# Two graph layers on eight cores: three more own units in the last block, four tiles kept from there, six read twice instead of ten

## The chip, the cores and the metric

The kernel runs as one program on the 8 NeuronCores of one Trainium2 chip. Each core works on its own eighth of the nodes, and no core waits for another. The time is in device microseconds and is that of the slowest core. PE is TensorE, DVE is VectorE, ACT is ScalarE, POOL is GpSimd and SP is SyncE.

## The reference, cut to what matters

```python
# x: 10000 x 128, adj: 10000 x 10000 (fp32)
h = item_feat @ W_item.T + b_item
x = layernorm(x + relu(adj @ h + x @ W_user.T + b_user))          # first layer
msg = x @ W + B
weights = where(adj < 1, exp(-(1/adj - 1)**2 / (2*0.5*0.5)), 0)   # MU = CUTOFF = 1, SIGMA = 0.5
x = layernorm(x + weights @ msg)                                  # second layer
```

## The kernel before

**Who computes what.** A core owns 1250 nodes. The second layer needs the messages of all 10000 nodes, so each core computes the first layer for every node, and the second layer only for its own ones. The nodes are cut into 79 tiles of up to 128: tiles 0 to 63 (full tiles of others' nodes), 64 to 68 (the rest of them, the last with 46 rows) and 69 to 78 (the own nodes).

**Blocks and units.** The first layer goes through the target nodes in 9 blocks: eight of 1024 columns and a last one of 558. Within a block the sum over the 79 source tiles streams through PE in units of two tiles (three in the last block, 128x1674). Among these stand 79 *own units*, one for each source tile, 128x1250: the adjacency from one source tile to the core's own nodes. An own unit serves both layers: it is multiplied for the first, and the weights of the second are made from it. All in all there are 427 units, numbered x.

**A unit's way.** SP loads it into one of seven `raw` buffers (L507) once PE has finished unit x - 7. ACT rounds it into `high` (L649), which has three buffers, so that it waits for PE to have finished unit x - 3. DVE makes the rest, `low` (L812). PE does three passes over it: high by high features (L864), high by low features (L868), low by high features (L873).

**Weights.** DVE masks the own unit into a weights buffer (L807, `w_mask`). ACT takes a logarithm (L642) and an exponential for the inverse (L638), then either ACT (L634) or DVE (L796) squares, and ACT takes the last exponential (L626 or L629). That is five steps of 1250 columns. PE then *applies* the tile: the messages of that tile times its weights, in fp32, are added to the sums of the second layer (L908). A tile can be applied only when its messages exist, which are made block by block (`sums`, `add`, `turn`, `stats`, `product`, `rstd`, `message`).

**Own units whose messages come late.** The messages of own tiles 69 to 78 exist only after all own units have been summed, since they come from the core's own rows of the first layer (`own_sums`, `own_add`, `own_turn`, `own_stats`, `own_rstd`, `own_product`, `own_message`; `own_in` adds the own rows to the second sums, L953). Those of tiles 64 to 68 exist only after the last block. So five of these tiles (74 to 78) have their weights made early, stored to HBM (L563) and loaded at the end; ten (69 to 73 and 64 to 68) are *reread*: their adjacency is loaded again (L566) and the weights are made near the end, in buffers laid over features that PE no longer needs (`over`).

**The order of the work** is fixed by hand. `place_units` says where each own unit stands, `place_stages` gives each step a number x, and every engine runs one loop over x: first the steps of that number, then unit x itself. On ACT the steps of the weights stand ahead of `high` of the same x, on DVE the norms, the squares and the masks ahead of `low`, and on PE the applies, turns and products behind the three passes of x. Each engine's queue is in order. In the last block (units 390 to 426) the nine own units 392, 395, ..., 416 have two stream units between them; after 416 come the last ten units and then only applies.

## Time and profile before

| | |
|---|---|
| time before, three runs | 1393.4, 1394.78 (median), 1412.92 us |
| profiled execution | 1395.21 us; span of its slowest core, core 1: 1393.3 us |
| spans of the cores | 1386.8 to 1393.3 us |
| busy share of the span | PE 95%, DVE 82%, ACT 77%, POOL 2% |
| HBM | 421.05 MB read, 3.84 MB written, 305 GB/s over the span |

The profile is that of core 1. Engine shares are averages over the whole span; the table of stretches and the timelines tell which engine sets the pace in each part. "Idle before" is the time for which an engine stood still ahead of an instruction, and the name behind the arrow is what ended it. The number behind a start in a timeline is a duration; since instructions overlap a little, the distance from one start to the next is the better price of an instruction in a full queue.

### The profile page before, as it was taken

To read this page: it belongs to the slowest core of one execution; us is meant where nothing else is said; L and a number is where in the kernel's file an instruction comes from. 1 tells how busy PE (TensorE), PEld (TensorE's weight loads), DVE (VectorE), ACT (ScalarE), POOL (GpSimd) and SP (SyncE) were. 2 spreads that over 40 slices of the span, in tenths; PEclk is the share of its full clock that TensorE was granted. 3 is DMA by queue.
4 is the path that set the end of the run, shared out by engine and by line. 5 is a ranking of instruction groups with operands and counts; after the bars stand their busy time and mean duration, and the time that the engine had idled before them with its cause. 6 is when DMAs were issued, how large, how long until landed. Compare 5 with 4: busy or idle time off the path is not lost.

```text
span 1393.3 us, 14894 instructions; the slowest of 8 cores (1386.8 to 1393.3 us)
## 1 busy us (share of the span) xinstructions
PE 1328.7 (95%) x5920; PEld 1047.7 (75%) x5920; DVE 1147.8 (82%) x994; ACT 1067.0 (77%) x782; POOL 23.3 (2%) x49
## 2 busy tenths in 40 slices
PE   6889999999999999999999999999999999999866
PEld 5668777777777787777777777777777777888734
DVE  4778879888988898889888998889788978887943
ACT  3656769788777888887788888887888878878742
POOL 1000000000000000000000000000000000000000
PEclk9999999999999999999999999999999999999979
DMA  8999999999999999999999999999999999999500
GB/s 251 328 311 331 322 336 332 328 325 337 333 328 312 339 332 325 340 328 342 323 313 333 336 324 337 328 337 333 308 307 333 336 331 323 322 313 310 178 0 19
DMA packets 68869, 425.87 MB, mean 306 GB/s; under 512 B 7918, under 2 KB 9808, under 8 KB 28864
## 3 DMA queue, kind: packets, MB, share of 16 engines
q1 hardware_dynamic: 63440, 406.07, 87.8%
q0 software_dynamic: 4784, 18.66, 4.5%
q8 instruction: 47, 0.77, 0.2%
q10 hardware_dynamic: 576, 0.20, 0.1%
q14 instruction: 22, 0.18, 0.0%
HBM read 421.05 MB, written 3.84 MB: 305 GB/s over the span
## 4 chain that ended last, share of the span: by engine, by line
PE 82%; DMA 8%; DVE 5%; ACT 3%; issue 2%; SPq 0%; DVEq 0%; ACTq 0%
PE stream L873 19%; PE stream L864 19%; PE stream L868 19%; PE second_own L908 10%; DMA raw<-adj 8%; PE first_own L873 2%; PE first_own L864 2%; DVE low L812 2%; PE first_own L868 2%; PE both_own L908 2%; ACT high L649 2%; PE stream L887 1%; PE spare L931 1%; PE both_own L873 1%; PE both_own L868 1%
## 5 line engine op out<-in xcount | busy, mean ns | idle before, releaser
L812 DVE TENSOR_TENSOR low<-raw,high 128x2048 fp32r<-128x2048 f32 (+2 forms) x427 | 884.3, 2083 | 193.0 <-ACT high L649 192.1
L649 ACT ACTIVATE high<-raw 128x2048 fp32r<-128x2048 f32 (+2 forms) x427 | 743.7, 1745 | 248.0 <-PE stream L873 160.6
L864 PE MATMUL stream<-high,feat_high 128*128 128x512 f32 (+4 forms) x1422 | 387.5, 395 | 21.7 <-ACT high L649 16.7
L873 PE MATMUL stream<-low,feat_high 128*128 128x512 f32 (+4 forms) x1422 | 371.1, 384 | 9.8 <-DVE low L812 9.6
L868 PE MATMUL stream<-high,feat_low 128*128 128x512 f32 (+4 forms) x1422 | 369.3, 383 | 0.0
L864 PEld LDWEIGHTS stream<-high,feat_high 128*128 128x128 f32 (+2 forms) x1422 | 257.5, 189 | 75.2 <-ACT high L649 23.7
L873 PEld LDWEIGHTS stream<-low,feat_high 128*128 128x128 f32 (+2 forms) x1422 | 261.1, 189 | 66.5 <-DVE low L812 16.4
L868 PEld LDWEIGHTS stream<-high,feat_low 128*128 128x128 f32 (+2 forms) x1422 | 261.9, 189 | 51.9
L908 PE MATMUL second_own<-weights,msg 128*128 128x512 f32 x256 | 120.8, 594 | 0.0
L807 DVE SCALAR_TENSOR_TENSOR weights<-raw 128x1250 f32<-128x1250 f32 x69 | 100.3, 1454 | 0.0
L642 ACT ACTIVATE weights<-weights 128x1250 f32<-128x1250 f32 x69 | 85.2, 1234 | 0.6 <-DVE weights L807 0.5
L638 ACT ACTIVATE weights<-weights 128x1250 f32<-128x1250 f32 x69 | 85.1, 1233 | 0.0
L908 PEld LDWEIGHTS second_own<-weights,msg 128*128 128x128 f32 x256 | 44.4, 190 | 33.7 <-issue 30.8
L873 PE MATMUL first_own<-low,feat_high 128*128 128x512 f32 (+1 forms) x158 | 50.4, 400 | 3.4 <-DVE low L812 3.3
L864 PE MATMUL first_own<-high,feat_high 128*128 128x512 f32 (+1 forms) x158 | 53.2, 418 | 0.1
L796 DVE SCALAR_TENSOR_TENSOR weights<-weights 128x1250 f32<-128x1250 f32 x35 | 50.9, 1454 | 0.0
L868 PE MATMUL first_own<-high,feat_low 128*128 128x512 f32 (+1 forms) x158 | 50.2, 399 | 0.0
L908 PEld LDWEIGHTS both_own<-weights,msg 128*128 128x128 f32 x128 | 24.3, 190 | 30.6 <-issue 30.6
L629 ACT ACTIVATE weights<-weights 128x1250 f32<-128x1250 f32 x35 | 43.2, 1235 | 0.9 <-DVE weights L796 0.9
L626 ACT ACTIVATE weights<-weights 128x1250 f32<-128x1250 f32 x34 | 42.0, 1234 | 0.0
L634 ACT ACTIVATE weights<-weights 128x1250 f32<-128x1250 f32 x34 | 41.9, 1233 | 0.0
L908 PE MATMUL second_own<-over,msg 128*128 128x512 f32 (+1 forms) x40 | 23.2, 710 | 13.1 <-ACT over L629 9.0
(129 smaller groups left out, 638.3 us busy)
## 6 DMA issues: line engine op xcount, KB each, us to landing
raw<-adj SPq DMA_DIRECT2D x312, 1024.0 KB, 10.7
raw<-adj SPq DMA_DIRECT2D x78, 625.0 KB, 9.9
raw<-adj SPq DMA_DIRECT2D x25, 837.0 KB, 8.7
over<-adj POOLq DMA_DIRECT2D x9, 625.0 KB, 10.2
x_blk<-x_t POOLq DMA_DIRECT2D x8, 512.0 KB, 10.7
early_weights<-weights POOLq DMA_DIRECT2D x5, 625.0 KB, 9.9
raw<-early_weights SPq DMA_DIRECT2D x5, 625.0 KB, 4.9
y<-item_t POOLq DMA_DIRECT2D x10, 256.0 KB, 8.6
```

The source lines that it names most:

```text
L626: nc.scalar.activation(w, w, ACT.Exp, scale=-2.0).then_inc(weighted, 1)
L629: nc.scalar.activation(w, w, ACT.Exp, bias=-2.0, scale=-2.0).then_inc(weighted, 1)
L638: nc.scalar.activation(w, w, ACT.Exp, scale=-1.0).then_inc(inverted, 1)
L642: nc.scalar.activation(w, w, ACT.Ln, bias=TINY).then_inc(logged, 1)
L649: nc.scalar.activation(high[x % HALVES][0:rows, 0:cols], raw[x % RAW][0:rows, 0:cols], ACT.Copy).then_inc(high_ready, 1)
L796: nc.vector.scalar_tensor_tensor(w, w, 2.0, w, ALU.subtract, ALU.mult).then_inc(dve_squared, 1)
L807: nc.vector.scalar_tensor_tensor(w, r, 1.0, r, ALU.is_lt, ALU.mult).then_inc(masked, 1)
L812: nc.vector.tensor_tensor(low[x % RAW][0:rows, 0:cols], raw[x % RAW][0:rows, 0:cols], f32(high[x % HALVES][0:rows, 0:cols]), ALU.subtract) ...
L864: nc.tensor.matmul(acc, feat_high[0:TILE[t], t, :], move_high[0:TILE[t], i * wide_all + at:i * wide_all + at + wide], start=starts and i = ...
L868: nc.tensor.matmul(acc, feat_low[0:TILE[t], t, :], move_high[0:TILE[t], i * wide_all + at:i * wide_all + at + wide], start=False, stop=Fal ...
L873: last = nc.tensor.matmul(acc, feat_high[0:TILE[t], t, :], move_low[0:TILE[t], i * wide_all + at:i * wide_all + at + wide], start=False, s ...
L908: last = nc.tensor.matmul(sums_own(2, j), message(t), w[0:TILE[t], at:at + wide], start=i == 0 and j < 2, stop=i == TILES - 1, skip_group_ ...
```

## The change

The own units stand elsewhere. The first eight blocks hold 67 instead of 70 of them (the ones at position 28 of blocks 2, 4 and 6 and at position 13 of block 7 are gone, and one more stands in block 1). The last block begins at unit 387 and holds twelve, at 388, 391, 394, 397 and then every second unit to 413: those of tiles 56 to 63, and those of own tiles 69 to 72. After 413 come thirteen stream units.

Own tiles 69 to 72 are no longer reread: their weights are made from these last units and kept until they are applied. Six tiles (73 and 64 to 68) are reread. A weights buffer is now chosen by a list of what is free: the three `weights` buffers or the spent features, which direct units may use too; a mask waits for the apply that the buffer's last use ends with, or for PE to be done with the features.

The last steps move too. The chain of the own rows begins three units sooner (`own_sums` at 416 instead of 419), its messages and `own_in` come at 424 and 425 instead of 427 and 428, and the weights of all but the last reread tile are made at even distances of two units, where before three were masked, logged and squared together at and after the last unit. PE applies tiles 69 and 70 at units 425 and 426, tile 71 right after the last block, then turns and multiplies the last chunks, and applies the other twelve in one row. The bytes are less by four tiles of 0.64 MB; the arithmetic is the same but for the rounding order.

```diff
@@ place_units
-        self.REREAD = list(range(self.FIRST_OWN, self.FIRST_OWN + 5)) + list(range(direct, self.FIRST_OWN))
+        self.HELD = list(range(self.FIRST_OWN, self.FIRST_OWN + 4))
+        self.REREAD = [self.FIRST_OWN + 4] + list(range(direct, self.FIRST_OWN))
...
-        for b in range(1, last):
-            own_unit(b, 13, (early if b in (1, 3, 5) else again).pop(0))
-        for b in (2, 4, 6):
-            own_unit(b, 28, again.pop(0))
+        for b in range(1, last - 1):
+            own_unit(b, 6 if b == 1 else 13, (early if b in (1, 3, 5) else again).pop(0))
+        for pos, t in zip((12, 13, 14, 15), self.HELD):
+            own_unit(last, pos, t)
         assert not early and not again
-        slots = [(b, pos) for b in range(1, last) for pos in (5, 10, 15, 20, 25, 30, 35, 40)][1:]
-        slots += [(last, pos) for pos in range(2, 19, 2)]
+        slots = [(1, pos) for pos in (9, 13, 17, 21, 25, 29, 33, 38)]
+        slots += [(b, pos) for b in range(2, last - 1) for pos in (5, 10, 15, 20, 25, 30, 35, 40)]
+        slots += [(last - 1, pos) for pos in (5, 10, 15, 19, 23, 27, 31, 35)]
+        slots += [(last, pos) for pos in (1, 3, 5, 7, 8, 9, 10, 11)]
@@ place_stages
-        late = [self.unit_at[last, pos] for pos in (19, 20, 22, 24, 26, 28)] + [end_x - 1, end_x, end_x + 1, end_x + 2]
...
-            offsets = dict(w_mask=0, w_log=2, w_invert=3, w_act_square=4, w_dve_square=3, w_exp=5)
-            if x >= end_x - 1:
-                offsets = dict(w_mask=0, w_log=0, w_invert=1, w_act_square=2, w_dve_square=1, w_exp=3)
...
-                stages = dict(sums=end_x, add=end_x, turn=end_x, stats=end_x + 1, product=end_x + 1, rstd0=end_x + 1,
-                              rstd=end_x + 1, message=end_x + 2)
+                stages = dict(sums=end_x, add=end_x, turn=end_x, stats=end_x + 1, product=end_x, rstd0=end_x + 1,
+                              rstd=end_x + 1, message=end_x + 1)
...
-                put("apply", max(x + 6, message_at[t] + 1), t)
-        for i, t in enumerate(self.own_tiles + list(range(self.FIRST_LAST, self.FIRST_OWN))):
-            put("apply", end_x - 1 + (i > 0) + (i > 3) + (i > 6) + 4 * (i > 9), t)
+        apply_at, at = {}, 0
+        for t in range(self.FIRST_LAST):
+            apply_at[t] = at = max(self.unit_of_own[t] + 7, message_at[t] + 1, at + 1)
+        own_from = done + 12
+        order = self.own_tiles + list(range(self.FIRST_LAST, self.FIRST_OWN))
+        for i, t in enumerate(order):
+            apply_at[t] = own_from + i if i < 2 else end_x if i == 2 else end_x + 1 if i < len(self.own_tiles) else end_x + 2
...
+        late = [done + 3 + 2 * i for i in range(len(self.REREAD) - 1)] + [end_x]
+        self.uses += [("reread", t, x) for t, x in zip(self.REREAD, late)]
+        ready, log_at = {}, 0
+        for u, (kind, t, x) in enumerate(self.uses):
+            log_at = max(x + 2, log_at + 2)
+            if x >= end_x - 2:
+                log_at = max(x + 1, end_x)
+            offsets = dict(w_log=0, w_invert=1, w_act_square=2, w_dve_square=1, w_exp=3)
+            put("w_mask", x, u)
...
+        free = [(-9, ("turn", i, 0), None) for i in range(WEIGHT_BUFFERS)]
+        free += [(self.done_with[first + over - 1], ("over", first, half), None)
+                 for first in range(0, self.TILES - over + 1, over) for half in range(2)]
+        self.place, self.held_by = [], []
+        for u, (kind, t, x) in enumerate(self.uses):
+            needed = x - (4 if kind == "reread" else 0)
+            turns = [f for f in free if f[1][0] == "turn"]
+            best = min(turns if min(turns)[0] + 3 <= needed else free, key=lambda f: (f[0], f[1]))
+            free.remove(best)
+            self.place.append(best[1])
+            self.held_by.append(best[2])
+            free.append((x + 9 if kind == "early" else apply_at[t], best[1], u))
@@ wait_weights_free
-            if kind == "over":
-                eng.wait_ge(multiplied, pl.done_with[turn + pl.over - 1] + 1)
-            elif turn >= WBUFS:
-                kind, t, _ = pl.uses[in_turn[turn - WBUFS]]
+            held_by = pl.held_by[u]
+            if held_by is not None:
+                held_as, t, _ = pl.uses[held_by]
+                if held_as == "early":
+                    eng.wait_ge(weights_stored[slot], stores_to(slot, u) * 16)
                 else:
                     eng.wait_ge(applied, apply_of[t] + 1)
+            elif kind == "over":
+                eng.wait_ge(multiplied, pl.done_with[slot + pl.over - 1] + 1)
```

The order of PE behind the last unit. `over` and `weights` name where a tile's weights lie, `raw` is a tile stored early and loaded again; L941 turns the last chunks, L952 multiplies them. Before:

```order
L920 MATMUL stream<-ident,x_blk 128x128 x4
L920 MATMUL stream<-ident,x_blk 46x128
L908 MATMUL second_own<-over_20_60,msg 128x512 x2
L908 MATMUL both_own<-over_20_60,msg 128x226
L908 MATMUL second_own<-raw,msg 128x512 x2
L908 MATMUL both_own<-raw,msg 128x226
L908 MATMUL second_own<-raw,msg 128x512 x2
L908 MATMUL both_own<-raw,msg 128x226
L931 MATMUL spare<-w_centred,x_blk 128x128 x3
L931 MATMUL first_own<-w_centred,x_blk 128x128
L931 MATMUL first_own<-w_centred,x_blk 46x128
L953 MATMUL second_own<-ident,x_own 128x128 x8
```

Now:

```order
L929 MATMUL second_own<-over_10_59,msg 128x512 x2
L929 MATMUL both_own<-over_10_59,msg 128x226
L929 MATMUL second_own<-over_20_60,msg 128x512 x2
L929 MATMUL both_own<-over_20_60,msg 128x226
L941 MATMUL stream<-ident,x_blk 128x128 x4
L941 MATMUL stream<-ident,x_blk 46x128
L952 MATMUL spare<-w_centred,x_blk 128x128 x3
L952 MATMUL first_own<-w_centred,x_blk 128x128
L952 MATMUL first_own<-w_centred,x_blk 46x128
L929 MATMUL second_own<-weights,msg 128x512 x2
L929 MATMUL both_own<-weights,msg 128x226
L929 MATMUL second_own<-over_20_61,msg 128x512 x2
```

Turn and product of the last chunks stand behind two applies, where they stood behind four and seven, and `own_in` (L953) is no longer behind the last unit.

The order of DVE at the last three units. `low3`, `low4`, `low5` and `low6` are of units 423 to 426; the `msg` rows are the messages of the own tiles. Before:

```order
L812 TENSOR_TENSOR low4_53<-raw4,high1 128x1674
L796 SCALAR_TENSOR_TENSOR over1_10_59<-over1_10_59 128x1250
L812 TENSOR_TENSOR low5_54<-raw5,high2 128x1674
L807 SCALAR_TENSOR_TENSOR over1_20_61<-over1_20_61 128x1250
L807 SCALAR_TENSOR_TENSOR over0_30_62<-over0_30_62 128x1250
L812 TENSOR_TENSOR low6_55<-raw6,high0 128x558
L725 TENSOR_TENSOR x_blk<-x_blk,feat 128x384
L725 TENSOR_TENSOR x_blk<-x_blk,feat 128x174
L788 SCALAR_TENSOR_TENSOR msg<-spare,n_rstd0,b_msg_bc 128x128 x4
L788 SCALAR_TENSOR_TENSOR msg<-first_own0,n_rstd0,b_msg_bc 128x128 x4
L788 SCALAR_TENSOR_TENSOR msg<-first_own1,n_rstd0,b_msg_bc 128x128
L788 SCALAR_TENSOR_TENSOR msg<-first_own1,n_rstd0,b_msg_bc 98x128
```

Now:

```order
L833 TENSOR_TENSOR low3_52<-raw3,high0 128x1674
L809 SCALAR_TENSOR_TENSOR msg<-spare,n_rstd0,b_msg_bc 128x128 x4
L809 SCALAR_TENSOR_TENSOR msg<-first_own0,n_rstd0,b_msg_bc 128x128 x4
L809 SCALAR_TENSOR_TENSOR msg<-first_own1,n_rstd0,b_msg_bc 128x128
L809 SCALAR_TENSOR_TENSOR msg<-first_own1,n_rstd0,b_msg_bc 98x128
L828 SCALAR_TENSOR_TENSOR over0_10_58<-over0_10_58 128x1250
L833 TENSOR_TENSOR low4_53<-raw4,high1 128x1674
L817 SCALAR_TENSOR_TENSOR over1_0_57<-over1_0_57 128x1250
L833 TENSOR_TENSOR low5_54<-raw5,high2 128x1674
L833 TENSOR_TENSOR low6_55<-raw6,high0 128x558
L746 TENSOR_TENSOR x_blk<-x_blk,feat 128x384
L746 TENSOR_TENSOR x_blk<-x_blk,feat 128x174
```

The own messages came behind the last `low` and stand now ahead of the last three but one; of masks (L807, now L828) and squares (L796, now L817) there are fewer between the last `low` steps.

The order of ACT among the own units of the last block: `high` of stream units has 1674 columns, that of own units 1250. Before:

```order
L649 ACTIVATE high<-raw 128x1674
L638 ACTIVATE weights<-weights 128x1250
L649 ACTIVATE high<-raw 128x1250
L649 ACTIVATE high<-raw 128x1674
L629 ACTIVATE weights<-weights 128x1250
L642 ACTIVATE weights<-weights 128x1250
L649 ACTIVATE high<-raw 128x1674
L638 ACTIVATE weights<-weights 128x1250
L649 ACTIVATE high<-raw 128x1250
L634 ACTIVATE weights<-weights 128x1250
L649 ACTIVATE high<-raw 128x1674
```

Now:

```order
L650 ACTIVATE over_10_58<-over_10_58 128x1250
L659 ACTIVATE weights<-weights 128x1250
L670 ACTIVATE high<-raw 128x1674
L655 ACTIVATE weights<-weights 128x1250
L663 ACTIVATE weights<-weights 128x1250
L670 ACTIVATE high<-raw 128x1250
L647 ACTIVATE weights<-weights 128x1250
L659 ACTIVATE weights<-weights 128x1250
L670 ACTIVATE high<-raw 128x1674
L663 ACTIVATE weights<-weights 128x1250
L670 ACTIVATE high<-raw 128x1250
```

Between two wide `high` steps there was one own unit to two wide ones, with five steps of weights to that; now own and stream units take turns, and the five steps of weights come to every two units.

## Rows read from the trace of the kernel before

**Rows 1.** Stretches: us; busy PE, PEld, DVE, ACT, POOL; PEclk, DMA share, GB/s.

```profile
0.00:240.00 240.00, 207.05 (x935) 163.90 (x936) 180.85 (x154) 151.46 (x110) 12.80 (x29) 0.97 0.98 317
240.00:1190.00 950.00, 950.00 (x4128) 748.57 (x4127) 821.87 (x621) 780.99 (x549) 4.77 (x9) 1.00 0.99 328
1190.00:1300.00 110.00, 108.41 (x612) 93.01 (x611) 93.57 (x91) 95.76 (x83) 5.75 (x11) 1.00 0.95 310
1300.00:1326.20 26.20, 20.13 (x116) 18.04 (x115) 23.40 (x48) 17.20 (x17) 0.00 (x0) 0.87 0.40 123
1326.20:1393.30 67.10, 43.07 (x135) 24.12 (x135) 28.10 (x83) 21.56 (x26) 0.00 (x0) 0.83 0.04 10
```

**Rows 2.** The chain that ended last: start, us, what; one step of each block.

```profile
679.33 1.72 PE stream L887 x4
...
826.06 1.72 PE stream L887 x4
...
971.11 1.72 PE stream L887 x4
```

**Rows 3.** Timeline of PE in the last block: start, us, line, operation.

```profile
1200.69 1.16 PE L864 MATMUL stream<-high,feat_high 128*128 128x384 f32 x6
...
1280.40 1.03 PE L864 MATMUL stream<-high,feat_high 128*128 128x384 f32 x6
...
1282.98 0.66 PE L864 MATMUL first_own<-high,feat_high 128*128 128x512 f32 x2
...
1284.74 1.88 PE L908 MATMUL second_own<-weights,msg 128*128 128x512 f32 x4
...
1286.68 1.16 PE L864 MATMUL stream<-high,feat_high 128*128 128x384 f32 x6
```

**Rows 4.** Timeline of ACT in the last block.

```profile
1255.40 1.23 ACT L642 ACTIVATE weights<-weights 128x1250 f32<-128x1250 f32 x1
1256.54 1.58 ACT L649 ACTIVATE high<-raw 128x1674 fp32r<-128x1674 f32 x1
1258.02 1.23 ACT L638 ACTIVATE weights<-weights 128x1250 f32<-128x1250 f32 x1
```

**Rows 5.** Timeline of DVE around unit 417 and at the last unit.

```profile
1281.64 1.46 DVE L807 SCALAR_TENSOR_TENSOR over<-over 128x1250 f32<-128x1250 f32 x1
1283.01 1.90 DVE L812 TENSOR_TENSOR low<-raw,high 128x1674 fp32r<-128x1674 f32 x1
...
1324.74 0.74 DVE L812 TENSOR_TENSOR low<-raw,high 128x558 fp32r<-128x558 f32 x1 [1.87 <-ACT high L649]
```

**Rows 6.** Groups of DVE from 1300 to 1331, the messages of the own tiles.

```profile
L788 DVE SCALAR_TENSOR_TENSOR msg<-first_own,n_rstd,b_msg_bc 128x128 f32<-128x128 f32 (+1 forms) x6 | 1.6, 344 | 0.0
...
L788 DVE SCALAR_TENSOR_TENSOR msg<-spare,n_rstd,b_msg_bc 128x128 f32<-128x128 f32 x4 | 1.1, 345 | 0.0
```

**Rows 7.** Waits of PE from 1190 to the end: us in total, times, longest.

```profile
PE second_own L908 <- ACT over L629: 9.0, 1, 9.0
PE stream L873 <- DVE low L812: 6.0, 2, 4.4
```

**Rows 8.** Timeline of PE behind the last unit; the idle time before a row in brackets.

```profile
1330.32 3.75 PE L908 MATMUL second_own<-over,msg 128*128 128x512 f32 x4 [4.15 <-issue]
...
1334.62 2.46 PE L908 MATMUL second_own<-over,msg 128*128 128x512 f32 x4
...
1351.21 3.75 PE L908 MATMUL second_own<-over,msg 128*128 128x512 f32 x4 [9.00 <-ACT over L629]
...
1361.42 2.05 PE L953 MATMUL second_own<-ident,x_own 128*128 128x128 f32 x16
...
1363.73 1.91 PE L908 MATMUL second_own<-raw,msg 128*128 128x512 f32 x4
...
1380.36 0.54 PE L908 MATMUL both_own<-over,msg 46*128 46x226 f32 x2
```

**Rows 9.** Waits of DVE from 1190 to 1300, the longest in total.

```profile
DVE low L812 <- ACT high L649: 15.4, 13, 1.9
```

More of the change, by code:

```diff
@@ L7 @@
 CORES = 8
+WEIGHT_BUFFERS = 3
 class Plan:
@@ new lines, in place_stages @@
+        self.act_squares = [kind != "reread" and u % 2 == 1 for u, (kind, _, _) in enumerate(self.uses)]
+        self.done_with = {}
+        for x in range(self.block_start[last], end_x):
+            for t in self.units[x][1]:
+                self.done_with[t] = x
+        self.over = over = self.OWN * 4 // (self.D * 4) + 1
+        free = [(-9, ("turn", i, 0), None) for i in range(WEIGHT_BUFFERS)]
+        free += [(self.done_with[first + over - 1], ("over", first, half), None)
+                 for first in range(0, self.TILES - over + 1, over) for half in range(2)]
```

58 lines of the change are left out of this document (21 added, 37 removed).

## The prediction

> **What bounds the kernel now.** I read the stretches first. Up to 240 us PE is busy for 207 of 240 us while the DMA engines are at 0.98; from 240 to 1190 it is busy for all 950 us, and from 1190 to 1300 for 108.4 of 110 [rows 1]. PE then sets the pace, and work taken out ahead of 1300 us is gained at PE's price. Behind that it is another kernel: from 1300 to the last unit PE is busy for 20.1 of 26.2 us while DVE is for 23.4, and from there on for 43.1 of 67.1 us [rows 1]. The waits say who holds it up: DVE's `low` for 6.0 us and late weights of ACT for 9.0 [rows 7]; 4.15 us more go by ahead of the first apply, until the messages of the own tiles are there [rows 8]. With the small ones PE stands still for some 20 us from unit 417 on, and the mean clock is 0.87 and 0.83 [rows 1]. This is all that a better order can win; the arithmetic stays.
>
> **Up to the last block.** The two distances between like points of blocks, 146.7 us with ten own units and 145.1 with nine [rows 2], price an own unit at 1.7 us. Three go: -5.1. One more tile, 54, is applied ahead of the last block. The eight applies from 1363.73 to 1380.9 took 17.2 us [rows 8], so one is 2.1. The last block's first unit began at 1200.7 [rows 3] and will at 1200.7 - 5.1 + 2.1 = 1197.7. In the first 240 us, where DMA decides, eight own units stand among the first 62 units in both; the one more in block 1 comes after that. I take 0. The bound is 0.64 MB at 317 to 331 GB/s, 2 us either way.
>
> **Own units in the last block.** A stream unit is 2.6 us of PE (1280.40 to 1282.98), an own unit 1.75 (to 1284.74) [rows 3]. From its first unit to unit 417 PE took 86.0 us (1200.69 to 1286.68), for 18 stream units, 9 own ones and 8 applies. Now unit 414 has 15, 12 and 9 ahead of it: 86.0 - 7.7 + 5.3 + 2.1 = 85.7. So unit 414 begins at 1283.4 if ACT and DVE keep up. ACT pays 1.14 for a step of 1250 columns and 1.5 for a wide `high` [rows 4]. By the order it has 35 steps of weights, 15 wide and 12 own `high` there, 39.9 + 22.5 + 13.7 = 76, and 1.7 of small ones: 78 us of 85.7, 91%. Before, 31 + 18 + 9 gave 72.6 + 1.7 of 86.0, 86%, with a PE that lost 1.6 us in 110. Where own and stream units take turns most densely, units 404 to 413, ACT has 33 us of work (17 steps of weights, 5 wide and 5 own `high`) and PE 33 (5 x 2.6 + 5 x 1.75 + 5 x 2.1 and a small product). Evenly matched, and ACT may be up to three units ahead. I take 0 more, and 8 as the other end, ACT's 78 us drawn out by a tenth.
>
> The new waits on weights buffers stand ahead of the masks on DVE, with `low` queued behind and PE behind that. Before, DVE waited for nothing but ACT's `high` in this stretch [rows 9], with an apply three units ahead of each mask; now the tightest mask (unit 413) has the same three and the others four or more. Nothing for it. POOL's reloads wait in the same way, but six transfers of 0.64 MB with the DMA engines at 0.40 behind 1300 us [rows 1] are not late. SP's loads of the five stored tiles follow units 420 to 426 through their `raw` buffers, as before, well ahead of the applies that need them.
>
> **From unit 414 to the last unit.** Thirteen stream units stand here with no apply among them until 425, so PE has little to do: DVE is the bound. From the mask at 1281.64, 5 us ahead of PE's unit 417, to the end of the last `low` at 1325.5 DVE took 43.8 us [rows 5]. The new stretch has three wide `low` more (+5.5; 1.9 recorded, 0.1 of it overlap), the messages of the own tiles (+2.7 [rows 6]) and two steps of weights less, at 1.37 (-2.7 [rows 5]): 49.3. If DVE is as far ahead, the last `low` ends 44.3 us behind the start of unit 414. But two things now stand ahead of PE's last unit: apply 69 (2.1) and `own_in` (2.3, from 1361.42 to 1363.73 [rows 8]). From the last wide `low`, 0.7 ahead of the end, PE needs 0.9 for the rest of unit 425, those 4.4 and 1.35 for unit 426: it ends 50.2 us behind the start of 414, at 1333.6. Before, it ended at 1330.32 - 4.15 = 1326.2 [rows 8]. So the stream ends 7.4 us later.
>
> **Behind the last unit.** Before, from there to the end of the last apply it took 1380.9 - 1326.2 = 54.7 us. Now PE has 14 applies, the turns and products of the last chunks (as many small matmuls as half to all of `own_in`, 2.3), and nothing to wait for: the first two applies cover `sums` and `add`, the masks and exponentials of all weights but the last two are done, and those two need some 14 us while seven applies and more stand ahead of them. 14 x 2.1 + 2.3 = 31.7, ends at 1365.3. From the last apply to the end of the span, norm and store, 12.4 us as before: 1377.7.
>
> **The clock.** The applies behind the 4.15 and 9.0 us of waiting began at half clock, 1.2 instead of 2.4 GHz: the first took 4.3 us (1330.32 to 1334.62) instead of 2.1 [rows 8]. The starved units from 420 on will bring one or two such falls; most of what they cost lies under DVE. I take 2, from 0 to 5: 1379.7.
>
> **The sum.** -3.0 up to the last block, -0.3 in it, so -3.3 at its 414th unit; +10.7 from there to the last unit against the 39.5 that units 417 to 426 took; -23.0 behind it; +2 for the clock: 1393.3 - 13.6 = 1379.7. The profiled execution took 1.9 us more than this span, and the median lies 0.4 under it: 1381.2. **I predict 1381 us**, 1.0% less. 2% is about what a measurement of this kernel can tell from no change, 28 us here.
>
> **The rivals.**
>
> *A: PE never starves.* If DVE's order leaves no holes and the clock holds, all that PE lost goes: the 20 us of standing still and 6.5 of half clock (two applies of 4.3 and the own products). 1394.8 - 26.5 = 1368. Against it: 49 us of DVE work stand against some 37 of PE from 414 on.
>
> *B: ACT sets the pace among the own units.* It has 91% there and depends on DVE's squares and masks. +3 to +9: 1384 to 1390.
>
> *C: the other side, the clock.* PE has 37 us of work in the 50 from 414 on. If the clock stays at half through all of it, that is 74 us; DVE no longer bounds it, PE does: 24 more, 1405. It decides from the point where half clock takes more than twice the gain, 28 us. For it: the stretch is longer and emptier than the one before, which had a mean of 0.87. Against it: 0.87 over 26.2 us is only 6.8 us at half clock, and a slow PE is a busy one.
>
> The Trainium skill (TensorE: Matmul & The Clock Gate, part 1) describes this as the default state being throttled and activity releasing it, and tells of kernels that fall back at each wait. By that rule C needs PE to idle again each time it has recovered; the trace agrees so far that the falls follow the idle times [rows 8]. A kernel that did so at every unit here would come out at C's time.
>
> *D: it doesn't do what it says.* The wait moves: DVE's `own_add`, norm and messages hold `low` longer than their work, since each waits for PE or ACT once (the sums, the turned rows, the product). Three such waits of 4 us on top of the 3.7 or so in DVE's 43.8, and nothing is left: 1392 to 1396.
>
> **How the numbers follow.** My forecast with its bounds (start 2, clock 0 to 5, small holes) reaches from 1374 to 1386 and gets 0.62. A 0.10 (1366 to 1374), B 0.13, D 0.10, C 0.05. The range is 1371 to 1392: it leaves out C, half of A and a part of D, less than 0.2. Faster by over 2% is under 1367: a corner of A, 0.04. Slower by over 2% is over 1423: 0.01. Within 2%: 0.95.
>
> **What would show it.** The last block's first unit at about 1198; unit 414 at 1283 with PE idle under 3 us since 1190 (B: over 5, waits for ACT's `high`); DVE busy over 90% from there to the last `low`, PE waiting for it for some 10 to 13 us; the last unit's end at 1333; behind it no wait of PE over 1 us until the last apply, about 32 us later; no mask that waits for an apply. It is wrong if PE waits for weights or messages behind the last unit, or if the last block starts later than 1200.

## The result and the profile after

The changed kernel takes 1387.73 us (median of 20 runs) and the kernel before 1393.84 (20 runs). The ratio is 0.9958, with an interval of 0.9950 to 0.9966: 0.4% faster, where 1.0% was forecast. That is within the 2% of "no change". The time lies 6.5 us above the forecast of 1381.2: of a gain of 13.6 us less than half came, 6.1. It lies inside the stated range, and inside rival B's 1384 to 1390, though not by B's way, as shown below. The profiled execution took 1389.21 us; its slowest core is core 4, with a span of 1386.4.

Stretches of the changed kernel, core 4, which answer to [rows 1]; the last three begin at the first unit of the last block, at unit 414 and at the end of the last unit:

```profile
0.00:240.00 240.00, 208.83 (x930) 162.43 (x931) 182.20 (x155) 152.37 (x110) 12.80 (x29) 0.98 0.98 316
240.00:1190.00 950.00, 948.09 (x4104) 744.62 (x4104) 816.50 (x618) 777.84 (x550) 4.78 (x9) 1.00 0.97 325
...
1203.80:1292.00 88.20, 86.17 (x466) 72.67 (x467) 73.08 (x80) 82.37 (x71) 2.75 (x6) 0.98 0.80 259
1292.00:1342.40 50.40, 42.10 (x263) 39.40 (x262) 43.52 (x68) 33.35 (x31) 0.91 (x2) 0.90 0.63 202
1342.40:1374.00 31.60, 31.60 (x100) 17.19 (x98) 9.47 (x31) 8.62 (x12) 0.00 (x0) 1.00 0.00 0
```

Behind the last unit PE is busy for all of the 31.6 us, where it stood still for 9.0 and 4.15 us before [rows 7, 8]. But in the second line PE, which was busy for all 950 us before, now lacks 1.9. What PE waited for, from 245 us to the last block's first unit:

```profile
PE stream L885 <- ACT y L618: 1.7, 2, 0.9
PE first_own L894 <- DVE low L833: 0.6, 1, 0.6
PE stream L894 <- DVE low L833: 0.5, 2, 0.3
```

and from there to the end (the 0.9 for `y` is the wait at 1203.83 once more; the 0.3 for `high` falls behind unit 414):

```profile
PE stream L894 <- DVE low L833: 8.0, 5, 3.2
PE first_own L894 <- DVE low L833: 1.9, 1, 1.9
PE stream L885 <- ACT y L618: 0.9, 1, 0.9
PE first_own L982 <- ACT y L676: 0.5, 1, 0.5
PE stream L885 <- ACT high L670: 0.3, 1, 0.3
```

PE's timeline, which answers to [rows 3] and [rows 8]: the end of a block, the last block's first unit, its unit 414, the last unit and the first and last applies behind it.

```profile
328.89 1.10 PE L894 MATMUL stream<-low,feat_high 128*128 128x512 f32 x4
330.86 1.45 PE L885 MATMUL stream<-high,feat_high 128*128 128x512 f32 x4 [0.87 <-ACT y L618]
...
1203.83 1.41 PE L885 MATMUL stream<-high,feat_high 128*128 128x384 f32 x6 [0.87 <-ACT y L618]
...
1292.09 1.01 PE L885 MATMUL stream<-high,feat_high 128*128 128x384 f32 x6
...
1341.99 0.45 PE L894 MATMUL stream<-low,feat_high 98*128 98x384 f32 x2
1342.27 1.91 PE L929 MATMUL second_own<-over,msg 128*128 128x512 f32 x4
1344.02 0.55 PE L929 MATMUL both_own<-over,msg 128*128 128x226 f32 x2
...
1373.48 0.54 PE L929 MATMUL both_own<-over,msg 46*128 46x226 f32 x2
```

From these marks the kernel falls into stages that are the same to about 0.1 us on nearly all cores, far finer than whole times can tell. All runs below are read by them. *Bulk* goes from the product with the user weights of block 1 (near 243 us) to the last block's first unit, *own* from there to the first unit behind the last own one (417 before, 414 now), *thin* from there to the end of the last unit, *applies* to the end of the last apply, *end* to the end of the span. Medians of the eight cores of one profiled execution, in us:

| | bulk | own | thin | applies | end |
|---|---|---|---|---|---|
| before | 955.7 | 86.0 | 39.4 | 54.2 | 12.4 |
| forecast for the change | 953.7 | 85.7 | 50.2 | 31.7 | 12.4 |
| changed | 958.9 | 86.8 or 88.3 | 50.2 | 31.6 | 12.4 |

(Bulk: 955.7 - 2.0. Of the -3.0 forecast ahead of the last block, 1.0 falls ahead of the product with the user weights, where an own unit now stands in place of a stream unit.) (Before, cores 2 and 3 took 958.0 in the bulk, where their granted clock was 0.81 for 15 us; the median leaves that out.) The last three stages came out as forecast; the bulk is 5.2 us over, and the own stretch 1.1 us on cores 1, 2, 3 and 7 and 2.6 on the other four.

### The profile page after: what moved, and what is told of

Same layout as the page of the kernel before. It is cut to its first block, busy times and chain, and to the rows that moved or that the text cites. A ratio compares the mean times of both kernels' runs of the same rounds, so it can differ in the third digit from the quotient of the medians.

```text
span 1386.4 us, 14894 instructions; the slowest of 8 cores (1377.6 to 1386.4 us)
## 1 busy us (share of the span) xinstructions
PE 1331.3 (96%) x5920; PEld 1047.1 (76%) x5920; DVE 1145.9 (83%) x992; ACT 1065.7 (77%) x784; POOL 21.2 (2%) x45
## 4 chain that ended last, share of the span: by engine, by line
PE 79%; DMA 9%; DVE 7%; ACT 3%; issue 2%; SPq 1%; DVEq 0%; ACTq 0%
PE stream L894 19%; PE stream L885 18%; PE stream L889 18%; PE second_own L929 10%; DMA raw<-adj 9%; DVE low L833 3%; PE first_own L894 2%; PE first_own L885 2%; PE first_own L889 2%; PE both_own L929 2%; ACT high L670 2%; PE stream L908 1%; PE spare L952 1%; DVE weights L828 1%; PE both_own L894 1%
## 5 line engine op out<-in xcount | busy, mean ns | idle before, releaser
L885 PE MATMUL stream<-high,feat_high 128*128 128x512 f32 (+4 forms) x1422 | 391.7, 398 | 17.7 <-ACT high L670 10.9
L828 DVE SCALAR_TENSOR_TENSOR weights<-raw 128x1250 f32<-128x1250 f32 x68 | 98.8, 1453 | 0.2 <-PE both_own L929 0.2
L929 PEld LDWEIGHTS second_own<-weights,msg 128*128 128x128 f32 x256 | 47.4, 189 | 35.5 <-issue 31.2
L894 PE MATMUL first_own<-low,feat_high 128*128 128x512 f32 (+2 forms) x158 | 50.7, 402 | 7.0 <-DVE low L833 7.0
L817 DVE SCALAR_TENSOR_TENSOR weights<-weights 128x1250 f32<-128x1250 f32 x35 | 50.9, 1454 | 1.6 <-ACT weights L659 1.6
L885 PE MATMUL first_own<-high,feat_high 128*128 128x512 f32 (+2 forms) x158 | 51.8, 409 | 0.0
L889 PE MATMUL first_own<-high,feat_low 128*128 128x512 f32 (+2 forms) x158 | 50.1, 398 | 0.0
L929 PE MATMUL both_own<-weights,msg 128*128 128x226 f32 x128 | 34.9, 354 | 0.0
```

Source lines behind the costliest of these rows:

```text
L817: nc.vector.scalar_tensor_tensor(w, w, 2.0, w, ALU.subtract, ALU.mult).then_inc(dve_squared, 1)
L828: nc.vector.scalar_tensor_tensor(w, r, 1.0, r, ALU.is_lt, ALU.mult).then_inc(masked, 1)
L885: nc.tensor.matmul(acc, feat_high[0:TILE[t], t, :], move_high[0:TILE[t], i * wide_all + at:i * wide_all + at + wide], start=starts and i = ...
L889: nc.tensor.matmul(acc, feat_low[0:TILE[t], t, :], move_high[0:TILE[t], i * wide_all + at:i * wide_all + at + wide], start=False, stop=Fal ...
L894: last = nc.tensor.matmul(acc, feat_high[0:TILE[t], t, :], move_low[0:TILE[t], i * wide_all + at:i * wide_all + at + wide], start=False, s ...
L929: last = nc.tensor.matmul(sums_own(2, j), message(t), w[0:TILE[t], at:at + wide], start=i == 0 and j < 2, stop=i == TILES - 1, skip_group_ ...
```

## The experiments

Each was timed in five rounds beside the kernel before; times are compared by ratio, since one of the chips had the kernel before at 1400.9 us (runs 5 to 8) and the others at 1394.0 to 1394.7.

**1. The ends of two blocks.** When PE has done a block's last unit, ACT copies the sums out, and the next block's first matmul into those banks waits. Before, an own unit at position 40, which adds into other banks, stood between any two blocks from block 1 on. The change took it away at the ends of blocks 1 and 7.

```diff
-        slots = [(1, pos) for pos in (9, 13, 17, 21, 25, 29, 33, 38)]
+        slots = [(1, pos) for pos in (9, 13, 17, 21, 25, 29, 33, 40)]
-        slots += [(last - 1, pos) for pos in (5, 10, 15, 19, 23, 27, 31, 35)]
+        slots += [(last - 1, pos) for pos in (5, 10, 15, 19, 23, 27, 31, 40)]
```

> The changed kernel with one thing undone: the last own unit of blocks 1 and 7 stands again at position 40, between its block and the next, and not at 38 and 35. Theory 1 (hand-over): where no own unit stands between two blocks, PE's first matmul of the new block waits for ACT to copy out the sums, 0.87 us of waiting and 1.3 us in all at each of two ends. Then both waits of stream on ACT's y are gone, the way from the user product of block 1 to the first unit of the last block is 956.3 us instead of 958.9, and the time is 2.6 us less than the changed kernel's, about 1385. Rival (the work removed from the first eight blocks was not PE's to gain; the time is set by what the DMA engines bring): 958.9 stays, within 0.5, and the time too.

1386.3 us, ratio 0.9945 (0.9933 to 0.9957). Stages 956.5 | 87.6 | 50.6 | 31.6 | 12.4. The bulk gave 2.4, and the waits for `y` are gone. Each of the two rows above shows 0.87 us of idling and a matmul that takes 0.3 us longer behind it. The own stretch is now 87.6 on all cores: the unit that moved to 386 brings its weight steps into it, and DVE's busy time there rises from 73 to 76 us and ACT's from 82 to 85 (core 3).

**2. Which own units ACT squares for.**

```diff
-        self.act_squares = [kind != "reread" and u % 2 == 1 for u, (kind, _, _) in enumerate(self.uses)]
+        self.act_squares = [kind != "reread" and u % 2 == 0 for u, (kind, _, _) in enumerate(self.uses)]
```

> The changed kernel with the squares given the other way round: tiles whose weights are of an even number are squared on ACT and those of an odd number on DVE. Theory 2 (collisions on DVE): the rest of what the first eight blocks lost, some 2.4 us at four to six places, and the wait of 1.9 us in the last block come where an own unit's mask and low, a square and the norm or the messages of a chunk stand in one row on DVE; by the other order the square is on ACT there. Then the way up to the last block is 956.5 to 957.5 instead of 958.9, and from its first unit to the unit behind the last own one 85.5 instead of 86.8. Rival: there are as many collisions in the other order, at other places: both stretches within 0.5 of 958.9 and 86.8.

1388.44 us, 0.9960 (0.9947 to 0.9973). Stages 959.3 | 88.0 | 50.8 | 31.6 | 12.4. The bulk came out as the rival. The pile-ups moved: from the user product of block 2 to that of block 7 the blocks take 146.5, 145.2, 145.1, 146.0 and 146.6 us, where in the changed kernel they take 145.2, 145.8, 146.5, 145.5 and 146.1. The own stretch is worse than either expected: PE waits for `low` 2.1 us in two places instead of 1.9 in one.

**3. ACT takes half of the squares of the tiles read twice.**

```diff
-        self.act_squares = [kind != "reread" and u % 2 == 1 for ...
+        self.act_squares = [u % 2 == 1 for ...
```

> The changed kernel with the squares of every second reread tile (weights 73, 75, 77) on ACT instead of DVE. Theory 3 (DVE sets the last thirteen stream units, as I forecast): two squares of 1.37 us less between unit 414 and the last unit, so 47.5 us instead of 50.2, and the time 2.7 less. Rival (the stretch is set by the hand-overs between ACT and DVE, since DVE was busy for 43.5 of 50.4 us there, and two more steps on ACT in the same chain cost what they save): 49.7 to 51.

1387.59 us, 0.9952 (0.9941 to 0.9964). Thin 49.0 to 49.5 instead of 50.2: 0.7 to 1.2 of the forecast 2.7, between theory and rival. Two of the three squares fall in this stage.

**4. Three applies moved out of the own stretch**, tiles 61 to 63 to units 417 to 419.

```diff
+        for i, t in enumerate(range(self.FIRST_LAST - 3, self.FIRST_LAST)):
+            apply_at[t] = at = done + 4 + i
```

> The changed kernel with the applies of tiles 61, 62 and 63 at units 417, 418 and 419, where PE has nothing but stream units and stands still for some 8 us, instead of at 408, 410 and 412. Theory 4 (PE sets the stretch of own units, DVE the one behind): 86.8 becomes 80.5 to 83 (ACT with 91% takes over on the way), 50.2 stays up to 52, net 3 to 6 us less. Rival (ACT is even with PE among the own units, so nothing is gained there, and the applies come on top behind): 86 and 52 to 56, the time 1 to 5 us more.

1388.48 us, 0.9960 (0.9949 to 0.9972). Own 82.8 (84.3 on three cores), thin 54.6: -4.0 and +4.4. The first came out as the theory, the second as the rival. On core 3 PE had waited 7.9 us for `low` in the thin stage; now it waits 3.4 for `low` and 3.4 for `high`, so that the three applies, 6.3 us of PE, filled only a little of the idle time.

**5. The apply one unit sooner.** The change also turned "six units behind the own unit" into seven. With run 1's edit:

```diff
-            apply_at[t] = at = max(self.unit_of_own[t] + 7, ...
+            apply_at[t] = at = max(self.unit_of_own[t] + (7 if self.unit_of_own[t] >= self.block_start[last] else 6), ...
```

> Two edits of the changed kernel: the last own units of blocks 1 and 7 are back at position 40, and ahead of the last block a direct tile is applied six units behind its own unit again, as in the kernel before, instead of seven. The question is the rest of what the first 958.9 us miss. Theory (cover): with every fifth unit an own one, six units behind puts the apply right behind the next own unit, where PE's 2.1 us cover DVE's mask (1.45 us) and low of that unit; with seven the apply comes one unit later, and DVE is late four or five times in the bulk. User product of block 1 to the first unit of the last block then goes from 956.5 us to 954 to 954.7, with no wait of PE for DVE's low there; the kernel takes about 1384 us. Rival (own price): three own units less are simply worth less than 1.7 us each, and the lateness is there in either placing: 956.5 us within 0.3, the kernel 1386.3. Behind 1200 us nothing changes by either.

Ratio 0.9927 (0.9910 to 0.9943). Bulk 955.3, 1.2 less where the theory wanted 1.8 to 2.5. The distances between like points of blocks tell why. Before, a block with nine own units and eight applies took 145.05 us [rows 2]; with seven units behind, the four such blocks took 145.2, 145.8, 146.5 and 145.5. With six they take 145.0, 145.0, 145.0 and 145.4: 2.6 less. But block 1, where own units now stand four or five apart, went from 147.25 to 148.75. So the size of the lateness was about right; six units suit the blocks where every sixth unit is an own one, and seven suit block 1. Why block 1 loses with six was not looked into.

Where it comes from, by the timeline of DVE with seven (run 1, core 3): an own unit's `low` at 813 us, the first of three in the last row, stands behind messages, a square and a mask.

```profile
809.24 1.12 DVE L785 SCALAR_TENSOR_TENSOR msg<-spare,rstd,b_msg_bc 128x128 f32<-128x128 f32 x4
810.27 1.45 DVE L817 SCALAR_TENSOR_TENSOR weights<-weights 128x1250 f32<-128x1250 f32 x1
811.64 1.45 DVE L828 SCALAR_TENSOR_TENSOR weights<-raw 128x1250 f32<-128x1250 f32 x1
813.01 5.86 DVE L833 TENSOR_TENSOR low<-raw,high 128x1250 fp32r<-128x1250 f32 x3
```

And PE there: it has nothing to do between `high` by low features and `low`, since its apply comes behind them.

```profile
813.70 0.27 PE L889 MATMUL both_own<-high,feat_low 128*128 128x226 f32 x1
814.51 0.73 PE L894 MATMUL first_own<-low,feat_high 128*128 128x512 f32 x2 [0.55 <-DVE low L833]
815.08 0.27 PE L894 MATMUL both_own<-low,feat_high 128*128 128x226 f32 x1
815.19 1.03 PE L929 MATMUL second_own<-weights,msg 128*128 128x512 f32 x2
```

With six the apply has been done before this unit, and the same four DVE steps in the same row cost PE nothing (run 9). There are three waits for `low` in run 1's bulk, 1.1 us together. Each costs some 0.3 more than it lasts, as at the block ends, so they make up some 1.9 of the 2.6 us; the rest, 0.1 to 0.2 in each block, shows no wait, and its cause stays open.

**6. The chunk of block 7 one unit later**, with run 1's edit.

```diff
+                if b == last - 1 and j == 0:
+                    for stage in ("stats", "product", "rstd0", "rstd", "message"):
+                        stages[stage] += 1
```

> Two edits of the changed kernel: the last own units of blocks 1 and 7 are back at position 40, and stats, product, norm and messages of the first chunk of block 7 come one unit later, so that DVE no longer has messages, a square, a mask and low of an own unit in a row at unit 394. Theory (pile-up on DVE): the stretch from the first unit of the last block to the first behind its last own unit was 87.6 us with the other edit alone against 85.7 forecast, since DVE's and ACT's steps pile up at single units; taking this pile away gives 86.5 us, the kernel 1385.2. Rival (the pace of ACT): ACT has 82 of 87 us there whatever stands at unit 394, and what is saved at one unit is waited for at the next: 87.4 to 87.8 us, the kernel 1386.3.

Ratio 0.9938 (0.9924 to 0.9953). Own 88.8 on all cores: worse by 1.2, outside of both. The statistics now stand ahead of a square, a mask and an own unit's `low`, and PE waits 1.1 us for that `low` (core 1); run 1 has no such wait.

**7. The first candidate**, the edits of runs 1, 3, 5 and 6 together.

> The candidate to beat both kernels: the last own units of blocks 1 and 7 at position 40, applies six units behind the own unit ahead of the last block, the first chunk of block 7 one unit later, and ACT takes half of the squares of the tiles read twice. If the single gains add up: 954.2 | 86.5 | 49.6 | 31.6 | 12.4 us by stage and a time of 1382 us, 0.6 to 0.9% under the kernel before by ratio (0.991). If the last stages only pass the wait on, as ACT took the place of DVE when it took over squares: 1384 us.

Ratio 0.9949 (0.9928 to 0.9969). 955.5 | 88.8 or 90.2 | 49.6 | 31.6 | 12.4. Bulk and thin come out as in runs 5 and 3; the own stretch is spoilt by run 6's edit, with a wait of 2.3 us for `low` and a fall of the clock on the five cores that have 90.2.

**8. The statistics of the own rows one unit later.**

```diff
-        ... own_stats=7, own_rstd0=8, own_rstd=8, own_product=8,
+        ... own_stats=8, own_rstd0=9, own_rstd=9, own_product=9,
```

> One edit of the changed kernel: the statistics of the own rows, their square root and product come one unit later (421, 422 and 422 instead of 420, 421 and 421); the messages stay. In the changed kernel DVE does the statistics (3 us) and a mask (1.45 us) between two low steps at unit 420, ACT stands 3.9 us at the logarithm that needs them with the next high queued behind it, and PE waits 2.7 us for low, its longest wait. Theory (a pile of own steps): apart, the two pieces are 3 and 1.5 us long and the buffers ahead take one of them: from the first unit behind the last own one to the last low pass 48.7 to 49.3 us instead of 50.3, the kernel 1386.6. Rival (DVE's sum decides): DVE is full from there to the last low step, and where a step stands within it makes no difference: 50.1 to 50.5, the kernel 1387.7. Other stages as they are.

Ratio 0.9966 (0.9955 to 0.9978). Thin 52.6 (up to 53.5): 2.4 worse, outside of both. Waits of DVE and of ACT in that stage:

```profile
DVE msg L809 <- PE first_own L967: 2.3, 1, 2.3
```

```profile
ACT over L663 <- DVE over L828: 5.8, 2, 3.7
ACT n_log L639 <- DVE n_var L722: 3.8, 1, 3.8
```

The product of the own rows stands behind PE's three passes of its unit, so DVE, which needs it for the messages, now waited 2.3 us for PE, and PE waited for DVE's `low` (10.8 us in five waits, 7.7 before the edit on the same core). The 3.9 us wait that I meant to take away stayed at 3.8.

**9. The candidate with what worked**: run 1's edit, run 3's, and six units behind only from block 2 to block 7.

> The candidate to beat both kernels, with the one edit that worked in each stage: the last own units of blocks 1 and 7 at position 40; applies six units behind the own unit, but only from block 2 to the last block (block 1, with its own units four apart, was 1.5 us slower that way); ACT takes half of the squares of the tiles read twice. By stage 953.9 to 954.3 | 87.6 | 49.5 | 31.6 | 12.4 us. Ratio to the kernel before 0.9915 to 0.9925, the chance that it is 0.994 or more being the rival that the mask chain of block 1 moves on. If the theory of cover is right in its size, the first part is within 0.3 us of the 953.8 that the prediction's prices give.

1383.61 us, ratio 0.9917 (0.9904 to 0.9931). 953.9 | 87.6 | 49.3 | 31.6 | 12.4. In the bulk PE waits for nothing on core 3, and 953.9 is within 0.2 of the prediction's prices.

**10. An exponential less on ACT.** With run 1's edit. It does the first exponential of the weights from the last block on for one column of 1250, so it does not compute those weights; nor do runs 11 and 14, which leave out the squares and both.

```diff
                     act.wait_ge(logged, u + 1)
+                    if pl.uses[u][2] >= pl.block_start[LAST]:
+                        w = w[:, 0:1]
```

> The changed kernel with the last own units of blocks 1 and 7 at position 40, and, for all weights from the last block's first unit on, ACT's first exponential (the inverse) is done on one column instead of 1250, so that the weights of those tiles are not computed in full. It takes about 12 x 1.1 = 13 us from ACT's 82 to 85 in the own stretch. Theory (ACT sets the pace among the own units): 87.6 us becomes the 85.7 of PE alone, or up to 0.5 less, and PE's waits for ACT's high (1.9 us) go. Rival (hand-overs through DVE): 87.0 to 87.6. Behind the last own unit, where ACT has 33 of 50 us: 50.3 to 51 if only DVE's row of steps decides; 49 or less if the chain between the two engines does, since the squares on DVE wait for the inverse.

Ratio 0.9935 (0.9921 to 0.9949). Own 86.5, thin 49.3. Some 10 us less of ACT give 1.1 in the own stretch: neither forecast, between the two. Behind the last own unit DVE has nearly as much work as in run 1 (42.7 us, 43.5 there), and yet 1.3 us came back: the hand-overs between ACT and DVE have a part in that stage.

**11. The squares less on DVE.** With run 1's edit, the same two lines ahead of DVE's square.

> The same kernel with full inverses on ACT, but DVE's squares of all weights from the last block's first unit on are done on one column instead of 1250, so that these weights are not computed in full: 6 x 1.4 = 8 us less of DVE's 73 in the own stretch, and 5 x 1.4 = 6.8 less of its 43 behind. Theory: in the own stretch, where ACT is full and DVE is not, 87.0 to 87.6 us as before the edit; behind the last own unit, where DVE is the bound, most of it is gained: 50.6 becomes 45 to 47. Rival (hand-overs: own rows' statistics, messages and the wait of ACT behind them decide, not DVE's sum): 48.5 or more, as when half of the squares went to ACT and only 0.7 to 1.1 came back.

Ratio 0.9914 (0.9900 to 0.9927). Own 87.3, thin 46.8 (two cores 47.8 and 48.1). Behind the last own unit DVE's work falls from 43.5 us in run 1 to 37.4, and the stage from 50.6 to 46.8: DVE's work is most of what bounds it.

**12. All squares of the last block on DVE**, in run 9's kernel. The edit compared a number left over from an earlier loop in place of each unit's own, so that the order stayed as in run 9.

> The candidate of this series with one more edit: DVE does the squares of all twelve own units of the last block, where ACT did six. ACT has 6.8 us less in the own stretch (some 76 of 87) and DVE 8.2 more (some 80). Theory (ACT sets the pace): the stretch goes from 87.6 to 86 to 86.7 us, the kernel 1 us under its sister without this edit. Rival (DVE is as near): low comes late where a square, a mask and low of an own unit stand in a row; 87.6 to 89, and a fall of the clock with it as in the changed kernel. Other stages as in the sister: 954 | 49.5 | 31.6 | 12.4.

1383.27 us, 0.9917 (0.9903 to 0.9930), all stages within 0.1 us of run 9: it is that kernel once more, and shows how well ratios repeat.

**13. The same, as it was meant.**

```diff
-        self.act_squares = [kind != "reread" and u % 2 == 1 for u, (kind, _, _) in enumerate(self.uses)]
+        self.act_squares = [u % 2 == 1 and not self.block_start[last] <= x <= done for u, (kind, _, x) in enumerate(self.uses)]
```

> What the run before was meant to be, whose edit left the order as it was: DVE does the squares of all twelve own units of the last block, where ACT did six; the rest as in the best kernel so far. ACT has 6.8 us less in the own stretch, DVE 8.2 more. With a whole step of ACT taken away from every own unit (11 to 13 us) the stretch went from 87.6 to 86.5. Theory (ACT sets the pace): half of that comes back here, 86.8 to 87.2 us. Rival (DVE is as near): low comes late where a square, a mask and low of an own unit stand in a row, 87.8 to 90 us, with a fall of the clock if the wait is near 2 us. Behind it 49.4 us as in the sister.

1381.27 us, 0.9909 (0.9894 to 0.9925). Own 88.8 on all cores: the rival. ACT 79.9, DVE 85.5 of 88.7 us, waits of PE on core 3:

```profile
PE first_own L894 <- DVE low L833: 3.2, 2, 1.7
PE stream L885 <- ACT high L670: 0.2, 1, 0.2
```

The kernel as a whole is no slower than run 9, within the intervals; its stages sum to 0.9 us more, and the cores of this profile reached the product in block 1 some 3 us sooner. That start scatters by up to 9 us between the cores of one execution, and is why the stages decide here and not the times.

**14. Both taken away.**

```diff
-                    nc.scalar.activation(w, w, ACT.Ln, bias=TINY)
+                    nc.scalar.activation(w, w, ACT.Ln, bias=1.0 if pl.uses[u][2] >= pl.block_start[LAST] else TINY)
```

with the edits of runs 10 and 11.

> The last own units of blocks 1 and 7 at position 40, and both ACT's first exponential and DVE's squares of all weights from the last block's first unit on are done on one column instead of 1250, and the logarithm of those weights is taken of one plus the value, so that they are not computed. The question is whether PE's own sum for the own stretch, forecast as 85.7 us, was right. Theory: neither engine binds then, and the stretch takes 85.5 to 85.9 us (87.6 with both in full, 86.5 without the exponential, 87.3 without the squares); so what the forecast missed there is 1.9 us of late high and low. Rival: PE's own price is higher, 86.3 to 86.6, and only 1.1 is lateness. Behind the last own unit: 46.8 us without the squares, 49.3 without the exponential; if DVE's sum alone decides, 46.8 again; if the hand-overs count as well, 45.5 or less.

Ratio 0.9886 (0.9865 to 0.9907). Own 86.3, and PE still waits 0.9 us of it for two `high`; the rest, 85.4, is PE's own price, 0.3 under the forecast. By the expected numbers it came out as the rival, though the trace bears out the price of PE that the theory was about. Thin 44.7 (two cores 45.6 and 45.7): the hand-overs count as well.

**15. All squares of the tiles read twice on ACT**, in run 9's kernel.

```diff
+        self.act_squares = [kind == "reread" or u % 2 == 1 for ...
```

> The best kernel so far with ACT doing all six squares of the tiles read twice instead of three. DVE gives 3 x 1.4 = 4.1 us to ACT, which has 37 of 48 us there. With the squares left out altogether 3.8 us of 6.8 came back; with three of six moved to ACT 0.7 to 1.3 of 4.1. Theory (DVE's sum is the bound, ACT has room): 48.2 to 48.9 us behind the last own unit instead of 49.4, and the kernel 0.5 to 1 us under its sister. Rival (ACT's own queue delays high and the small steps of the own rows as much as DVE is relieved): 49.4 to 50.5.

1379.6 us, ratio 0.9894 (0.9879 to 0.9910). 953.8 | 87.6 | 46.9 | 31.6 | 12.9. The thin stage fell below what the theory gave, by 2.4 us against run 9: the first three squares moved gave 0.7 to 1.3 us (runs 3 and 9), the other three 2.4, though in both cases two fall in this stage, 2.7 us of DVE. Why the second pair gave more is open. Stretch from its first unit behind the last own one, core 3, run 9 and run 15:

```profile
1284.80:1334.20 49.40, 41.01 (x263) 38.39 (x262) 40.92 (x66) 36.02 (x34) 0.00 (x0) 0.93 0.56 181
```

```profile
1283.70:1330.50 46.80, 40.15 (x263) 37.77 (x262) 38.24 (x64) 38.25 (x36) 0.00 (x0) 0.96 0.54 183
```

DVE and ACT are now level at 38.2 us. This is the best kernel of the study: 1.1% under the kernel before, and 0.6% under the changed one by the two ratios.

## Why the prediction was wrong, point by point

**Up to the last block: this is the step that failed.** The prediction said that work taken out ahead of 1300 us is gained at PE's price. I priced three own units at 1.7 us and an apply at 2.1 and put what else the new order does to PE at nothing. Both prices hold: with the new waits undone, run 9 has 953.9 against 953.7. But the changed kernel has 958.9, 5.2 over, and the last block starts at 1203.8, later than the 1200 that the prediction itself named as a sign of being wrong. Two things that can be read from the order of the changed kernel, and that I did not look for in the part that is "full", make up 5.0 of it:
- No own unit between blocks 1 and 2 and between 7 and 8, 2.4 us (run 1). PE's queue has nothing else there while ACT copies the sums.
- The apply seven instead of six units behind, 2.6 us (runs 1, 5 and 9 together). The apply used to cover DVE's longest row. I asked what covers the new waits on weights buffers, which are nothing in the trace (0.2 us, once), and not what had covered `low`.

**The first 240 us.** I took 0 for the start, but -1.0 of the -3.0 lies ahead of the product of block 1, where an own unit stands in place of a stream unit. That product is reached at 242.7 us before and 242.9 after, by the medians. Nothing is seen to be gained there, where the DMA engines are at 0.98; but the cores of one execution differ by 7 us at this point, so one execution of each does not show it.

**Own units in the last block.** PE's sum was right (85.4 against 85.7, run 14). ACT's was 4 us short: it is busy for 82.4 us, not 78. It runs two units ahead of PE, so the stretch holds its steps of units 389 to 415, and among them 39 steps of weights instead of 35. Lateness, taken as 0 with 8 as its other end, is 1.1 us, and 2.6 where the clock falls. Rival B gave the wait to ACT alone. In the changed kernel PE's only wait inside this stretch is the one of 1.9 us for an own `low`, and none is for `high`. With run 1's edit it is both engines: taking 10 us from ACT gives 1.1 us, 6 from DVE 0.3, handing six squares from one to the other costs 1.2.

**From unit 414 to the last unit, and behind it.** 50.2 forecast, 50.2 found; 31.7 and 31.6. The path was right as well: the last `low` ends 44.6 us behind the start of unit 414, at 1336.7, where 44.3 was forecast.

```profile
1334.20 2.54 DVE L833 TENSOR_TENSOR low<-raw,high 128x1674 fp32r<-128x1674 f32 x2
```

That DVE's work is most of the bound is shown by runs 11 and 15, and that hand-overs add to it by runs 10 and 14. What I had wrong inside it is that DVE would be busy over 90%: it is for 43.5 of 50.4 us, 86%, and the rest are waits, which my sum held because I took it from a stretch of time before that had some too. PE waited for DVE for 8.0 us, under the 10 to 13 named.

**The clock.** 2 us were added for falls behind unit 420. The granted clock is 0.90 from unit 414 to the last, and yet nothing is lost beyond the 50.2; 1.5 us were lost in a place that I did not name. Core 4, around the own unit at 1223 us:

```profile
1224.15 0.26 PE L889 MATMUL both_own<-high,feat_low 128*128 128x226 f32 x1
1226.35 0.72 PE L894 MATMUL first_own<-low,feat_high 128*128 128x512 f32 x2 [1.93 <-DVE low L833]
1226.91 0.27 PE L894 MATMUL both_own<-low,feat_high 128*128 128x226 f32 x1
1227.02 1.66 PE L952 MATMUL spare<-w_centred,y 128*128 128x128 f32 x8
1228.33 1.88 PE L885 MATMUL stream<-high,feat_high 128*128 128x384 f32 x6
1230.00 1.36 PE L889 MATMUL stream<-high,feat_low 128*128 128x384 f32 x6
1231.20 1.03 PE L894 MATMUL stream<-low,feat_high 128*128 128x384 f32 x6
```

and the same place on core 3:

```profile
1219.19 0.73 PE L894 MATMUL first_own<-low,feat_high 128*128 128x512 f32 x2 [1.94 <-DVE low L833]
1219.76 0.27 PE L894 MATMUL both_own<-low,feat_high 128*128 128x226 f32 x1
1219.87 1.06 PE L952 MATMUL spare<-w_centred,y 128*128 128x128 f32 x8
1220.68 1.07 PE L885 MATMUL stream<-high,feat_high 128*128 128x384 f32 x6
```

The same wait, and the next stream pass takes 1.88 us at the lower level, 1.2 GHz, on the one and 1.07 at 2.4 GHz on the other. The Trainium skill (TensorE: Matmul & The Clock Gate, part 1) says that "activity releases the throttle"; the trace agrees: the granted clock on core 4 is 0.59 from 1227.0 to 1231.2 us, with PE busy throughout, and 1.00 behind it. Rival C did not come.

**The sum**, for core 4: +6.1 at the last block's first unit (5.2 in the bulk, 1.0 from the first 240 us), +2.6 in the own stretch, +0.1 behind it, -2 for the clock, which was added and cost nothing behind unit 414: 6.8 for the 6.7 us by which 1386.4 misses 1379.7.

**The rivals.** D gave a time of 1392 to 1396 and waits of DVE in its own chain. Its longest ones there are 1.9 us and less, besides 6.3 for the turned rows of the last chunks, beside PE's applies. A, that PE never starves, did not come either: PE stands still for 8.3 us of the thin stage, and in run 15 still for 6.7.

## What to carry to other kernels

In a part where the bounding engine is busy all the time, price not only the work that goes but ask what stands between each pair of dependent steps of the other engines in its queue, before and after; applying all tiles one unit later cost 2.6 us here, more than an own unit taken out gives, 1.7. Look at the seams of an order (the ends of blocks) first, and compare stages between fixed marks, not whole times: here they told 0.3 us apart where the times scatter by 3. When one engine's work is most of what bounds a stage, and another has room, move work off it before shifting its steps: behind the last own unit a shift in time (run 8) made it slower, and the move of squares to ACT gave 3.3 us (50.2 to 46.9). Where both engines are nearly full, as among the own units, neither a shift (run 6) nor a move (run 13) helped.

## What the hardware showed that I had not expected

The stages of one program agree to 0.1 us between most cores, but the start, up to the product of block 1 at 237.8 to 244.9 us in one execution, does not; the slowest core is among those that started last. A single wait of 1.93 us of PE in a stretch where it is busy for 86.2 of 88.2 us was enough for the granted clock to fall on four of eight cores, and 1.5 us were lost besides the wait. The same wait brought the fall on four cores in run 3 and on three in run 4, and one of 2.3 us on five in run 7.
